# Local values per token block with key windows by SBUF copies, setup products inside the first convolution, last batch's norms by halves

**Trace summary.** One profiled execution on the slowest core, in us unless ns is written; L12 is line 12 of the kernel. 1 busy time (PEld: TensorE's weight loads), 2 busy tenths in 40 slices (PEclk: granted clock), 3 DMA queues, 4 the chain that ended last, 5 costly groups with the idle time before them and its releaser, 6 DMA issues.

```text
span 1567.3 us, 27868 instructions
## 1 busy us (share of the span) xinstructions
PE 1392.9 (89%) x8544; PEld 1182.8 (75%) x8545; DVE 804.7 (51%) x2197; ACT 445.0 (28%) x787; POOL 582.6 (37%) x397
## 2 busy tenths in 40 slices
PE   6979999798997999888741999999889999999997
PEld 5865888567885788747630888888778888888886
DVE  4544667765777667745773333333233333333332
ACT  1322244232433234331400222222212222222222
POOL 1001231026300453025544742247877483832211
PEclk9988999998999999998975999999999999999999
DMA  6000000010002000012005141114223423121111
GB/s 196 1 27 27 1 1 1 28 54 28 1 1 81 1 28 1 1 54 82 1 0 138 38 112 28 27 24 111 62 59 105 121 75 62 21 37 28 28 15 18
DMA packets 63010, 67.57 MB, mean 43 GB/s; under 512 B 20928, under 2 KB 55232, under 8 KB 62880
## 3 DMA queue, kind: packets, MB, share of 16 engines
q1 hardware_dynamic: 36992, 47.50, 9.5%
q0 software_dynamic: 15680, 18.69, 7.3%
q10 hardware_dynamic: 10224, 0.08, 0.3%
HBM read 48.22 MB, written 18.30 MB: 42 GB/s over the span
## 4 chain that ended last, share of the span: by engine, by line
PE 47%; DVE 7%; POOL 4%; issue 3%; DMA 2%; POOLq 2%; ACT 0%; SPq 0%; ACTq 0%; DVEq 0%
PE ps L684 34%; PE ps L1092 3%; POOL WS L617 2%; PE ps L792 1%; PE ps L938 1%; PE ps L801 1%; PE ps L1069 1%; DMA out_tokens<-YB,YI 1%; POOLq L657 1%; PE ps L842 1%; POOL expert_lists L602 1%; DMA raw<-in_W 1%; POOL WS L621 1%; DVE shared L1516 1%; PE ps L908 1%
## 5 line engine op out<-in xcount | busy, mean ns | idle before, releaser
L684 PE MATMUL ps<-WS,XTh 128*128 x1136 | 390.2, 404 | 10.6 <-POOL WS L621 9.5
L1894 DVE TENSOR_TENSOR HB<-SA,ps 128x512 f32<-128x512 f32 x142 | 97.6, 687 | 399.2 <-ACT SA L1296 399.2
L684 PEld LDWEIGHTS ps<-WS,XTh 128*128 128x128 f32 x1136 | 215.8, 190 | 57.8 <-issue 12.1
L684 PE MATMUL ps<-WS,HTh 128*128 x1136 | 237.5, 293 | 0.8 <-POOL WS L621 0.5
L684 PE MATMUL ps<-WS,XTl 128*128 x568 | 226.0, 398 | 0.0
L1296 ACT ACTIVATE SA<-ps 128x512 f32<-128x512 f32 x142 | 84.9, 598 | 434.3 <-PE ps L684 434.3
L648 POOL DMA_INDIRECT out_tokens<-YB,YI x71 | 113.3, 1596 | 206.7 <-DVE YB L1904 156.1
L684 PEld LDWEIGHTS ps<-WS,HTh 128*128 128x128 f32 x1136 | 184.6, 189 | 1.2 <-issue 1.2
L602 POOL DMA_INDIRECT expert_lists<-ent,posi x64 | 61.8, 965 | 270.9 <-DVE posi L1729 252.9
L684 PE MATMUL ps<-WS,HTl 128*128 x568 | 159.7, 281 | 0.0
L561 POOL TENSOR_TENSOR shared<-shared,lmx 128x384 f32<-128x384 f32 x64 | 52.7, 827 | 191.0 <-DVE lmx L1520 190.4
(11 more groups left out here) (307 smaller groups left out, 2565.8 us busy)
## 6 DMA issues: line engine op xcount, KB each, us to landing
raw<-in_W SPq DMA_DIRECT2D x16, 1024.0 KB, 10.5
raw<-in_V SPq DMA_DIRECT2D x8, 1024.0 KB, 8.6
xin<-in_x SPq DMA_DIRECT2D x4, 1024.0 KB, 4.9
xb<-in_xtok SPq DMA_DIRECT2D x4, 1024.0 KB, 5.4
out_tokens<-tb SPq DMA_DIRECT2D x4, 1024.0 KB, 4.5
normed_rows<-Vw SPq DMA_DIRECT2D x4, 1024.0 KB, 7.5
EN<-expert_lists ACTq DMA_DIRECT2D x71, 1.0 KB, 1.7
XB<-normed_rows,EN POOLq DMA_INDIRECT x71, 2.8
```

The source lines that it names most:

```text
L684: mm = pe.matmul(to, left[l], right[r], start=(k == 0 and n == 0), stop=(k == last and n == 2))
L1894: dve.tensor_tensor(HB[:, h, :], SA[:, h, :], psums[h][:, 512:1024], ALU.mult).then_inc(hb_done, 1)
```

**Old kernel.**

- median of 3 runs: 1570.52 us (1568.94 to 1572.2)
- the profiled execution: 1569.19 us, span 1567.3 us
- mean granted TensorE clock: 0.952
- TensorE busy: 1392.9 us, 89%
- VectorE busy: 804.7 us, 51%
- ScalarE busy: 445.0 us, 28%
- GpSimd busy: 582.6 us, 37%

**Reference program.**

```python
# full attention on a 32x32 image, B=4, C=256
h = group_norm(x); q, k, v = h@wq.T+bq, h@wk.T+bk, h@wv.T+bv
x = x + (softmax(q @ k.T * C**-0.5) @ v) @ wo.T + bo
# local and global attention, 8 heads of 32, on t = ln(tokens of x)
scores = einsum('bhqd,bhkd->bhqk', q, k) * SCALE
scores = where(|key - query| > 16, -inf, scores)
local = ln(softmax(scores) @ v)
summ = softmax(qg @ kx.T * SCALE) @ vx           # 16 global tokens read all
glob = ln(softmax(qs @ kg.T * SCALE) @ vg)       # all read the 16
t = t + concat(local, glob) @ out_w.T + out_b
# experts on ln(t), top 2 of 8
for e in range(8):
    h = silu(x @ W[e]) * (x @ V[e])
    y = y + gw[..., e:e+1] * (h @ W2[e])
```

**Change tried.**

- Local values are computed for 8 blocks of 128 tokens (`values`, two PSUM jobs `w0` and `w1` instead of four) and written to `vn`, a view of `loT`. Four DMAs from SBUF to SBUF (`load_windows`) copy them into the 16 overlapping windows `Vw`; the first reader waits for `windows_loaded`. The rows of `Vw` that no copy writes are set to zero once.
- The setup products and their VectorE steps are placed between steps of the first batch's `f`.
- In the last batch the output steps, the norms and the routing go by halves of four tiles (`ROUTES` is 2 there).
- The first expert's weights are loaded right after the last `f`; ScalarE makes their upper parts in the last batch's `m` and GpSimd the lower parts, by half tiles, in its loop.
- In the last batch GpSimd's subtraction of the row maxima goes; VectorE writes them negated, and ScalarE takes them as a bias, per pair of heads, and sums the exponentials itself.
- `FIRST`, `TURN` and `LAST_TURN`, the orders of the weave, are others.

```diff
--- before.py
+++ after.py
@@ -69,13 +69,16 @@
 def mix_steps(b):
 
     extra = {0: ["kv"], 1: ["qk"], 2: ["vm"], 3: ["gg"], 11: ["a2_0"], 12: ["a2_1"], 13: ["lt0"]}
-    steps = [["s1", "k0", "k1"], ["q0", "q1"], ["w0", "w1"], ["t1", "w2", "w3", "ax"], ["L0", "L1", "sm", "L2", "L3"]]
+    steps = [["s1", "k0", "k1"], ["q0", "q1"], ["w0", "w1"], ["t1", "ax"], ["L0", "L1", "sm", "L2", "L3"]]
     for i in range(NB):
         steps.append([f"LT{i}"] + extra.get(i, []) + ([f"L{i + 4}"] if i + 4 < NB else []))
         if i % 2:
             steps.append([f"LP{i // 2}"])
     steps += [["a2t0", "gl0"], ["lt1", "a2t1", "gl1"]]
-    return steps + [[f"U{t}", f"U{t + 1}"] for t in range(0, NT, 2)] + [[]]
+    n = NT // ROUTES[b]
+    for j in range(ROUTES[b]):
+        steps += [[f"U{t}", f"U{t + 1}"] for t in range(n * j, n * (j + 1), 2)] + [[]]
+    return steps
 
 
 def route_steps(b):
@@ -89,9 +92,9 @@
               "s": "A", "k": "A", "q": "A", "w": "D", "t": "AD", "ax": "D", "L": "D", "sm": "D", "kv": "D", "qk": "D", "vm": "D",
               "gg": "D", "a": "D", "lt": "D", "LT": "A", "LP": "AD", "a2t": "A", "gl": "D", "U": "D", "rk": "D"}
 TAIL = 7
-FIRST = "mfmfmfmmffmfmfmfmmmmffmffmfmfmfmmmmmmfmfmfmmfmffmfmffmmfmfmfffmff"
-TURN = "mmmffmrfrrmfmmffmffmmmmfmfmfmmfmfmfmmmmmmfmfmfmffmfmfmfmffmfmfffmffmfm"
-LAST_TURN = "mrmrmmrmmmmmmmmmmmmmmmmmmmmmmmmmmmmmmmmmmrrrrrr"
+FIRST = "fmfmfmmmfmfmffmfmfmmfmfmfmffmmmfmmmmmmfmffmmffmffmfmfmfmmfmfffmff"
+TURN = "mmrmffmfrrfmmfmffmfmmmmmmfmfmfmfmfmmmmmfmfmfmfmfmfmfmfmfffmmfmfffmfmff"
+LAST_TURN = "mrmrmmrmmmmmmmmmmmmmmmmmmmmmmmmmmmmmmmrmmrrmmrrr"
 ORDER = "f" * (5 + 3 * NT + 2) + FIRST + TURN + TURN + LAST_TURN
 
 
@@ -245,6 +248,7 @@
         xnT = sb("xnT", [P, CC, NPAD], stack=s1)
         kT = sb("kT", [P, CC, NPAD], stack=s1)
         LSN, LTN = 4 * PAIRS * KB, 2 * PAIRS * P
+        vn = loT[:, :, :].rearrange("p c n -> p (c n)").rearrange("p (t c) -> p t c", t=NT)
         shared4 = sb("shared4", [P, LSN + LTN], stack=s1)
         a1 = shared4[:, 0:N]
         a1T = shared4[:, N:2 * N].rearrange("p (t n) -> p t n", t=NT)
@@ -422,6 +426,7 @@
         raw_ready = sem("raw_ready")
         hi_ready = sem("hi_ready")
         lo_ready = sem("lo_ready")
+        windows_loaded = sem("windows_loaded")
         entries_loaded = [sem(f"entries_loaded{k}") for k in range(D)]
         gathered = [sem(f"gathered{k}") for k in range(D)]
         xt_done = sem("xt_done")
@@ -500,6 +505,10 @@
             o_v = out[0:TOK, :].rearrange("(b t p) c -> p b t c", p=P, t=NT)
             xs_v = xs[0:TOK, :].rearrange("(b t p) c -> p b t c", p=P, t=NT)
 
+            def load_raw(e):
+                for k, (name, n) in enumerate((("W", CC), ("V", CC), ("W2", FH))):
+                    sp.dma_start(raw[:, k, :].rearrange("p (c f) -> p c f", c=n), a[name][e].rearrange("(c p) f -> p c f", p=P)).then_inc(raw_loaded, 16)
+
             def load_channels(b):
                 sp.wait_ge(full_done, PLAN.done("f", b - 1, f"T{NT - 1}"))
                 sp.dma_start(xin[:, :, :], x_v[:, b, :, :]).then_inc(x_loaded, 16)
@@ -514,27 +523,36 @@
                 sp.dma_start(o_v[:, b, :, :], tb[:, :, 0:C]).then_inc(rows_stored, 16)
                 sp.dma_start(xs_v[:, b, :, :], xr).then_inc(rows_stored, 16)
 
+            def load_windows(b):
+
+                sp.wait_ge(drained_of["m", "D"], PLAN.drained("m", b, "D", "w1"))
+                if b > 0:
+                    sp.wait_ge(rows_stored, b * 32)
+                two = Vw[:, :, :].rearrange("p (u v) c -> p u v c", v=2)
+                sp.dma_start(two[HALF:KB, :, 0, :], vn[0:KB - HALF, :, :]).then_inc(windows_loaded, 16)
+                sp.dma_start(two[0:HALF, 1:NT, 0, :], vn[P - HALF:P, 0:NT - 1, :]).then_inc(windows_loaded, 16)
+                sp.dma_start(two[0:KB - HALF, :, 1, :], vn[P - (KB - HALF):P, :, :]).then_inc(windows_loaded, 16)
+                sp.dma_start(two[KB - HALF:KB, 0:NT - 1, 1, :], vn[0:HALF, 1:NT, :]).then_inc(windows_loaded, 16)
+
             load_channels(1)
+            load_windows(0)
             load_tokens(1)
             for b in range(1, B - 1):
                 load_channels(b + 1)
                 keep(b - 1)
+                load_windows(b)
                 load_tokens(b + 1)
+            sp.wait_ge(full_done, PLAN.done("f", B - 1, "X1"))
+            load_raw(0)
             keep(B - 2)
-
-            def load_weights(e):
-                for k, (name, n) in enumerate((("W", CC), ("V", CC), ("W2", FH))):
-                    sp.dma_start(raw[:, k, :].rearrange("p (c f) -> p c f", c=n), a[name][e].rearrange("(c p) f -> p c f", p=P)).then_inc(raw_loaded, 16)
+            load_windows(B - 1)
+            keep(B - 1)
+            sp.sem_inc(raw_ready, PARTS)
+            for e in range(1, E):
+                sp.wait_ge(lo_ready, PARTS * e)
+                load_raw(e)
                 sp.wait_ge(raw_loaded, 48 * (e + 1))
                 sp.sem_inc(raw_ready, PARTS)
-
-            sp.wait_ge(full_done, PLAN.done("f", B - 1, "X1"))
-            sp.wait_ge(tb_biased, B)
-            load_weights(0)
-            keep(B - 1)
-            for e in range(1, E):
-                sp.wait_ge(lo_ready, PARTS * e)
-                load_weights(e)
             for k in range(D):
                 sp.wait_ge(y_added[k], 16 * len(range(k, TILES, D)))
             sp.wait_ge(zeros_stored, 32)
@@ -557,6 +575,8 @@
 
                 def sub(i):
                     k = i % 4
+                    if b == B - 1:
+                        return
                     pool.wait_ge(lmax_ready, b * NB + (i + 1))
                     pool.tensor_tensor(Ls[:, k], Ls[:, k], lmx[:, k].unsqueeze(2).to_broadcast([P, PAIRS, KB]), ALU.subtract).then_inc(lsub_ready, 1)
 
@@ -583,10 +603,16 @@
                         sub(i + 4)
                     if i + 2 < NB:
                         norm(i + 2)
+                    if b == B - 1 and 1 <= i <= 2 * PARTS:
+                        k, half = (i - 1) // 2, slice((i - 1) % 2 * WSIZE // 2, ((i - 1) % 2 + 1) * WSIZE // 2)
+                        pool.wait_ge(hi_ready, k + 1)
+                        ins = pool.tensor_tensor(WS[:, 0, k, 1, half], raw[:, k, half], WS[:, 0, k, 0, half].bitcast(F32), ALU.subtract)
+                        if i % 2 == 0:
+                            ins.then_inc(lo_ready, 1)
                     yield
                     if i % 2:
                         yield
-                for _ in range(TAIL):
+                for _ in range(len(mix_steps(b)) - len(mix_steps(0)) + TAIL):
                     yield
 
             def route(b):
@@ -620,10 +646,6 @@
                     pool.sem_inc(held, 1)
                 pool.tensor_tensor(to[1], raw[:, k, :], to[0].bitcast(F32), ALU.subtract).then_inc(lo_ready, 1)
 
-            upto(steps, len(ORDER) - len(full_steps(0)) - LAST)
-            pool.wait_ge(raw_ready, PARTS)
-            for k in range(PARTS):
-                split(k, 0, k + 1)
             for _ in steps:
                 pass
             pool.wait_ge(table_ready, 1)
@@ -793,12 +815,12 @@
                                            start=(k == 0), stop=(k == CC - 1))
                     mm.then_inc(mix_done, 1)
 
-                def window_values(j):
+                def values(j):
                     ps = job(f"w{j}")
                     for t in range(4):
-                        at = (4 * j + t) * QB
+                        at = HALF + (4 * j + t) * P
                         for k in range(CC):
-                            mm = pe.matmul(ps[0:KB, C * t:C * (t + 1)], xnT[:, k, at:at + KB], lvT[:, k, :], start=(k == 0), stop=(k == CC - 1))
+                            mm = pe.matmul(ps[:, C * t:C * (t + 1)], xnT[:, k, at:at + P], lvT[:, k, :], start=(k == 0), stop=(k == CC - 1))
                     mm.then_inc(mix_done, 1)
 
                 pe.wait_ge(drained_of["f", "A"], PLAN.drained("f", b, "A", "X0"))
@@ -810,8 +832,8 @@
                 for c in range(CC):
                     project(f"q{c}", lambda k: lqT[:, k, c * P:(c + 1) * P])
                 yield
-                window_values(0)
-                window_values(1)
+                values(0)
+                values(1)
                 yield
 
                 ps = job("t1")
@@ -819,8 +841,6 @@
                 for t in range(NT):
                     mm = pe.transpose(ps[:, t * P:(t + 1) * P], a1[:, t * P:(t + 1) * P], ident[:, :])
                 mm.then_inc(mix_done, 1)
-                window_values(2)
-                window_values(3)
 
                 ps = job("ax")
                 now("A", "t1")
@@ -930,7 +950,7 @@
                     if i % 2:
                         ps = job(f"LP{i // 2}")
                         if i == 1:
-                            now("D", "w3")
+                            pe.wait_ge(windows_loaded, (b + 1) * 64)
                         for u in range(2):
                             now("A", f"LT{i - 1 + u}")
```

(70 more changed lines are left out.)

**Effect.** Change in run time: -2.6%.

The changed kernel takes 1530.18 us (median of four runs, 1526.19 to 1533.07) against 1569.94 us before (its three runs above and a fourth): 39.8 us less, a ratio of 0.9742 with a 95% interval of 0.9729 to 0.9756. The profiled execution took 1526.19 us, 4 us under its median, so the traces differ by 42.9 us where the medians differ by 39.8 us.

A forecast was written before the change was run, and what follows sets the result against it. TensorE bounds the first three batches, chains between TensorE and VectorE the last batch and setup. 25 + 12 + 11 + 4 - 3 = 49 us, about 50 with removed drains: 1520 us, between 1507 and 1536 us.

The forecast's parts named there:

- the step on the halved norms: Last batch: first eight scatters leave while the second half is computed, the last eight wait only for their positions; about 4 us saved.
- the halved value products: Local values in each batch: 16 windows fall to 8 token blocks, about 7 us of TensorE each, 28 us, 25 counted.
- The step from "TensorE has almost no idle time before these products" to "their removal is time removed": Local values: the group had only 0.4 us of idle before a 7.15 us half, so each batch loses about 7 us.
- the copies of the values into their windows hide: Window copies in each batch: they have some 30 us until their first reader and should hide.
- Setup products: Between 103.6 us and 123.4 us: moved inside the convolution, they save net 12 us.
- a stretch of 20 us to remove and 8 us of work to find again inside the attention: Setup products: they stand for about 20 us and should cost some 8 us inside the convolution.
- GpSimd's split of weights beside VectorE: Last tail: four VectorE operations lose about 12 us beside the split; moving it to ScalarE and the attention loop returns 11 us.
- Exponentials by pair on ScalarE and half splits on GpSimd: Exponentials with their sums load ScalarE more, and the half splits load GpSimd: 3 us lost.

**Why the prediction was nearly right in sum, and which of its steps missed.**

The forecast was 1520 us, 50 us less, with a range of 1507 to 1536 us; the kernel takes 1530.18 us, 39.8 us less. The direction and the main terms held; the step on the halved norms failed, and others were mis-sized. The trace of the changed kernel is of an execution 4 us under its median, so differences between traces come out larger than those between medians.

**The main cause is the halved value products.** Local values are formed once per token instead of once per overlapping window, so each of the four batches loses 32 TensorE instructions of 380 ns, which start about 220 ns apart (7.15 us for 32 of them). The forecast counted 25 us in all, from a piece of 7.15 us on the chain in each batch. With the windows' products put back alone, the kernel took 1553.19 us: they are worth 23.0 us of the 39.8 us. In that kernel's trace the four batches, the last one up to its first combine, were 7.7, 5.4, 6.8 and 7.1 us longer, 27.0 us in all, with TensorE busy 7.5 us longer in the third at the same granted clock of 0.96. The step from "TensorE has almost no idle time before these products" to "their removal is time removed" was right. So was that the copies of the values into their windows hide, though with less room than the 30 us the forecast gave them: in the last batch they are issued 22.1 us ahead of their first reader and land some 12 us ahead of it.

**Setup products: forecast 12 us, measured 9.4 us in the medians** by putting them back behind the first attention (1539.55 us), and 12.2 us in the traces, where the first product of the mix then came at 128.40 us instead of 116.24 us. The terms were a stretch of 20 us to remove and 8 us of work to find again inside the attention. The traces of these two kernels bear both out within about 1 us: with the products put back, 22.4 us lie between the end of the attention's last copy and the first product of the mix, and 3.4 us with the change, 19.0 us less; and the attention ends 6.8 us later with the change. Against the kernel before, though, the mix starts only 7.6 us earlier (19.0 us became 3.4 us, and the attention ends 8.1 us later), because the new order of the weave puts a wait of its own there, for which the forecast had no term. TensorE's waits after the change (us in total, times, longest) show it:

```profile
PE ps L722 <- DVE mv_gn L1430: 4.4, 2, 4.2
```

The new order starts with the next batch's full attention, and TensorE waits 4.2 us there for the group statistics that VectorE has still to make. Whether that order gives the time back further on was not tested.

**GpSimd's split of weights beside VectorE: forecast 11 us, measured 11.9 us.** The split ran beside the end of the last batch's attention (777.4 to 802.7 us, the first combine at 804.8 us). With it put back at the end of the attention loop the kernel took 1542.11 us. Four VectorE operations of 0.17 to 0.69 us then took 3.08, 3.89, 2.47 and 4.47 us, as in the trace before the change. The forecast read this from durations that were several times those of their shapes, and that reading held. It had no term for TensorE: its 64 instructions in that stretch were busy for 11.53 us at a mean granted clock of 0.72 with the split put back, and for 9.39 us at 1.00 with the change.

**The norms by halves: forecast 4 us saved, and this step failed.** Its first half was right: from the first combine, the last scatter is issued after 40.7 us instead of 45.9 us. But the time ends with its landing, and that rose from 4.68 us to 11.02 us, because the scatter now goes out while the second expert's 3 MB of weights move. Two stores of rows, 2 MB, go out just ahead of that load. Before the change, the first of the stores went out at 826.50 us and the last scatter at 850.66 us, 24.2 us later; after it, at 788.15 us and 801.79 us, 13.6 us later. The forecast stopped at the issue and had no term for the landing. With the load of weights held until the first gathers had landed, all else as changed, the stores too, the landing was 4.08 us, the stretch from the first combine to the first expert product 53.3 us instead of 60.1 us, and the kernel took 1524.63 us. Held only until the scatters had landed, the load met the next short transfer instead, the 1 KB load of a list, which took 7.04 us instead of 1.74 us, and nothing was won (1530.43 us). With the halves undone and the load left in place, that stretch was 57.9 us and the kernel took 1526.51 us, no more than with the halves. So the halves are worth 4.7 us (57.94 less 53.25 us) once the load is out of the way, and nothing, or a loss, with it in the way.

**Exponentials by pair on ScalarE and half splits on GpSimd: forecast 3 us lost, only 0.5 us of loss was seen.** It is the half splits': with them and ScalarE's upper parts taken out of the loop again, the last batch up to its first sum of the global exponentials took 90.73 us instead of 91.20 us. The last batch up to its first combine fell from 127.48 us to 104.65 us, by 22.8 us. Putting the products back costs 7.1 us of that, putting the split back 13.5 us (118.17 us); 2.2 us are left for the rest, a gain. No run took the exponentials alone, so that share is only a difference.

The parts undone one at a time give 23.0 + 9.4 + 11.9 = 44.3 us, and the halves -3.7 us by the medians, 40.6 us together against 39.8 us. Each has an uncertainty of some 3 us, so the agreement says that no large part is missing, not more. Of the 10 us by which the forecast was too high, the halves make up most: 4 us were added for them and, by the medians, 3.7 us lost. The values and the setup came out 4.6 us under their terms together, and the loss that was not seen made up for a part of it; that much of the sum's agreement is luck.

**What stays open.** With the products put back, the third batch took 192.97 us, where the kernel before took 187.25 us with as many products; the other two woven stretches were within 1.2 us of before. It has a mean granted clock of 0.96 instead of 0.99, and more idle time of TensorE (23.7 us instead of 21.2 us). The new order of the weave, the earlier load of weights and the clock were not taken apart.

**What to carry to other kernels.**

When producers finish earlier, follow the last one to its landing, and ask which bulk transfer it now meets; a store or prefetch that nobody needs soon is held until the short transfers of the critical chain are through, all of them and not the first alone. Read each VectorE duration against its shape: an operation several times longer than its like, ending with a GpSimd operation, names a conflict that moves away with the GpSimd work. For a product in a stretch where its engine is always busy, its busy time is a fair price of its removal: here 28.4 us less busy gave 23.0 us in the medians and 27.0 us in the traces.

**What the runs showed of the hardware.**

**VectorE and GpSimd.** Not every VectorE operation is held up while GpSimd works. In the timeline of the kernel before, GpSimd and then VectorE:

```profile
781.08 4.83 POOL L621 TENSOR_TENSOR WS<-raw,WS 128x2048 fp32r<-128x2048 f32 x1
...
781.48 0.67 DVE L1585 TENSOR_REDUCE asm<-a 128x32 f32<-128x512 f32 x1
782.18 0.35 DVE L1586 RECIPROCAL asm<-asm 128x32 f32<-128x32 f32 x1
782.57 3.90 DVE L1587 TENSOR_TENSOR a<-a,asm 128x512 f32<-128x512 f32 x1
```

The reduction with one SBUF input keeps its 0.67 us, and the product with two SBUF inputs takes 3.90 us. It fits this that the half splits cost only 0.5 us in the loop: VectorE's operations beside them that the rows after the change show have at most one SBUF input, the other being PSUM, and keep their time (GpSimd's half split, then VectorE):

```profile
722.28 2.36 POOL L609 TENSOR_TENSOR WS<-raw,WS 128x1024 fp32r<-128x1024 f32 x1
...
722.52 0.56 DVE L1550 TENSOR_TENSOR shared<-ps,band 128x384 f32<-128x384 f32 x1 [0.87 <-PE ps L862]
723.12 0.55 DVE L1554 TENSOR_REDUCE lmx<-shared 128x4 f32<-128x384 f32 x1
```

The Trainium skill, page "SBUF — State Buffer", section "Who interferes with whom", states that a VectorE instruction with two SBUF inputs contends with a GpSimd instruction that reads SBUF, that in a mode with two ports whoever issues first keeps the shared port pair for the whole instruction while the other is blocked, and that on trn2 a reduction never contends. The traces agree: 3.90 us for the product against 0.67 us for the reduction above.

**Short transfers beside bulk ones.** The last of 16 scatters landed in 4.03 to 4.68 us with the load of weights held back or issued some 23 us ahead, and in 11.02 us with it issued 12.5 us ahead (9.98 to 10.13 us in the three kernels with the values, the setup or the split put back, which left that load as it was); the 1 KB load of a list took 1.73 us with that load held back and 7.04 us when 3 MB had been issued 0.9 us ahead of it. The queues are different ones (GpSimd's, ScalarE's and SyncE's). The Trainium skill, page "DMA: Bandwidth & Descriptors", section "Queues, rings and completion order", states that each DMA engine goes round between the queues that have work for it, a packet at a time. The runs agree in so far as a separate queue did not keep the 1 KB load at its 1.73 us.
